# A fused decoder kernel: new engine orders in the five pipeline slots after the last first scores, sums of the last three tiles in banks of their own, row scatters at other points

### What does this kernel compute?

```python
x = layernorm(x + softmax((x @ K.T) * scale) @ V)            # 512 shared keys, scale per sequence
q, k, v = rope(x @ Wq), rope(ctx @ Wk), ctx @ Wv             # 16 heads of 8
score = where(mask == 0, -1e4, q @ k.T / sqrt(8))
x = layernorm(x + softmax(score) @ v @ Wo + bo)
probs = softmax(x @ router_W + router_b); top1 = argmax(probs)
y = relu(x @ W1[top1] + b1[top1]) @ W2[top1] + b2[top1]
out = layernorm(x + probs[top1] * y)
```

### What does the change do?

In the slots without a, the transposes and sums of the tiles no longer share one bank pair: the attention sums and output projection of tiles 13, 14 and 15 go to `ps_s`, `ps_pt` and `ps_s`. A tile's transposes therefore no longer wait for the second sum of the tile ahead of it, and in the slot of the last r they stand before the output projection. The filler matmul (`keep_warm`) that opened each of slots 16 to 18 is made once, in slot 18. On VectorE the subtraction of the largest score stands behind the rotary products in slot 16 and ahead of the second sum in slot 17; in the other slots with a the order is as it was. The choice and the placing of batch 1 stand at other points of slots 17 and 18, the placing reads the ranks from PSUM without ScalarE's copy, and ScalarE makes that batch's exponentials at the start of slot 18. On GpSimd the scatters of batch 0 stand ahead of the second norm's root in the slots with a, and behind the rotary sum and the root in those without; the five scatters of batch 1 are put into slots 18 (three) and 19 (two), where all five stood in slot 19. The rest of the diff moves VectorE's statements, unchanged, into named functions, left out here.

```diff
@@ -212,9 +212,17 @@
         ps_x2t = ps_p[:, 2 * P:3 * P]
         ps_sc = psum("ps_sc", [P, 2 * BANK])
         ps_bt = psum("ps_bt", [P, 2 * BANK])
-        ps_ov = ps_bt[:, 0:P]
-        ps_os = ps_bt[:, P:2 * P]
-        ps_wo = ps_bt[:, 2 * P:2 * P + D]
+        out_home = {NT - 3: ps_s, NT - 2: ps_pt, NT - 1: ps_s}
+
+        def ps_ov(t):
+            return out_home.get(t.index, ps_bt)[:, 0:P]
...
-                into, total = ps_pt[:, 0:n * E], ps_pt[:, n * E:(n + 1) * E]
+                home = ps_sc if b == NB - 2 else ps_pt
+                into, total = home[:, 0:n * E], home[:, n * E:(n + 1) * E]
...
+            def transpose_scores(r):
+                pe.wait_ge(sd_ready, r.done)
+                if 0 < r.index <= NT - 3:
+                    pe.wait_ge(r2_ready, r.index)
+                for h in range(HPAIR):
+                    mm = nc.tensor.transpose(ps_bt[:, h * P:(h + 1) * P],
+                                             sd_sb[r.place][:, 2 * h:2 * h + 2, :].rearrange("p h k -> p (h k)"),
+                                             ident)
+                    if h % CG == CG - 1:
+                        mm.then_inc(bt_ready, 1)
+
             def slot(a, p, q, r, w, c):
                 ranked = [b for b in range(NB - 1) if c and c.index == BATCHES[b][1]]
-                if not a and r:
-
-                    pe.wait_ge(s_scaled, NT)
-                    keep_warm(1, ps_s[:, :])
+                if r and not q:
+
+                    pe.wait_ge(bt_copied, r.index * 2)
+                    keep_warm(1, ps_bt[:, 0:BANK])
...
                 for b in ranked:
-                    if a:
+                    if b == 0:
                         wait_before(pe, r1_ready, a)
                         rank(b)
...
+                if r and not q:
+                    transpose_scores(r)
+                for b in ranked:
+                    if b:
+                        rank(b)
                 if w:
 
                     pe.wait_ge(ao_ready, w.done)
-                    nc.tensor.matmul(ps_wo, ao[:, :], w_o[:, :], start=True, stop=True).then_inc(wo_ready, 1)
+                    nc.tensor.matmul(ps_wo(w), ao[:, :], w_o[:, :], start=True, stop=True).then_inc(wo_ready, 1)
...
-                    for b in ranked:
-                        pe.wait_ge(rank_copied, b + 1)
+                    if 0 in ranked:
+                        pe.wait_ge(rank_copied, 1)
...
                 if c:
                     pe.wait_ge(x2t_copied, c.done)
+                    if not a:
+                        pe.wait_ge(v_copied, q.done if q else NT)
                     if not q:
-                        pe.wait_ge(v_copied, NT)
                         wait_before(pe, log_copied, c)
                     nc.tensor.matmul(ps_log, x2t[:, :], r_w[:, :], start=True, stop=True).then_inc(log_ready, 1)
-                for b in ranked:
-                    if not a:
-                        pe.wait_ge(r1_ready, NT)
-                        rank(b)
-                if r:
-                    pe.wait_ge(sd_ready, r.done)
-                    if w:
-                        pe.wait_ge(r2_ready, w.done)
-                    for h in range(HPAIR):
-                        mm = nc.tensor.transpose(ps_bt[:, h * P:(h + 1) * P],
-                                                 sd_sb[r.place][:, 2 * h:2 * h + 2, :].rearrange("p h k -> p (h k)"),
-                                                 ident)
-                        if h % CG == CG - 1:
-                            mm.then_inc(bt_ready, 1)
+                if r and q:
+                    transpose_scores(r)
...
                 if r:
 
                     pe.wait_ge(v_copied, r.done)
+                    if r.index == NT - 3:
+                        pe.wait_ge(s_scaled, NT)
+                    if r.index == NT - 2:
+                        pe.wait_ge(r1_ready, NT)
+                    if r.index == NT - 1:
+                        pe.wait_ge(r2_ready, NT - 2)
...
+            def values(q):
+                if q.index == 0:
+                    act.wait_ge(setup_done, SETUP)
+                act.wait_ge(v_ready, q.done)
+                wait_before(act, bo_ready, q, 2)
...
                 for b in ranked:
                     if a:
                         copy_rank(b)
+                    else:
+                        exp_logits(b)
...
+                if q and not a:
+                    values(q)
                 if r:
...
-                if q:
-                    if isinstance(q.index, int) and q.index == 0:
-                        act.wait_ge(setup_done, SETUP)
-                    act.wait_ge(v_ready, q.done)
+                if q and a:
                     if c:
                         act.wait_ge(log_copied, c.done)
-                    wait_before(act, bo_ready, q, 2)
-                    for m in range(2):
-
-                        rows = slice(m * S, (m + 1) * S)
-                        cp = nc.scalar.copy(
-                            vz[q.place][rows, :, :].rearrange("p a (g c) -> p a g c", g=2)[:, :, :, m * HD:(m + 1) * HD],
-                            ps_v[rows, :].rearrange("p (n g j d) -> p n j g d", n=2, g=2, d=HD))
-                    cp.then_inc(v_copied, 1)
+                    values(q)
...
-                    if not a:
-                        copy_rank(b)
-                    exp_logits(b)
+                    if a:
+                        exp_logits(b)
 
...
             def slot(a, p, q, r, w, c):
...
+                    largest_scores(q)
+                if w and q and not p:
+                    subtract_largest(q)
                 if w:
...
+                    second_sum(w)
+                if q and a:
+                    subtract_largest(q)
                 if w:
...
+                    second_moments(w)
                 if p:
...
+                    rope_products(p)
+                if q and p and not a:
+                    subtract_largest(q)
+                if c and c.index == BATCHES[NB - 2][1]:
+                    dve.wait_ge(rank_ready, NB - 1)
+                    place(NB - 2, ps_sc)
                 if c:
...
+                    add_router_bias(c)
+                if c and c.index == BATCHES[NB - 2][1] - 1:
+                    dve.wait_ge(log_copied, BATCHES[NB - 2][1])
+                    choose(NB - 2)
                 if w:
...
+                    normalise2(w)
                 if a:
...
+                    first_sum(a)
                 for b, (lo, hi) in enumerate(BATCHES[:-1]):
...
+                    if b == 0 and c and c.index == hi - 1:
                         dve.wait_ge(log_copied, hi)
                         choose(b)
...
+                    if b == 0 and c and c.index == hi:
                         dve.wait_ge(rank_copied, b + 1)
                         place(b, rank_sb[b])
                     if c and c.index == hi + 1:
@@ -997,24 +1073,47 @@
                     pool.wait_ge(x1_ready, p.done)
                     nc.gpsimd.tensor_tensor(x1b[:, bass.ts(p.index, D)], x1[p.place][:, :], bo_bc[:, :],
                                             ALU.add).then_inc(x1b_ready, 1)
-                if w:
-                    root(mv2[:, 1:2], ve2, var2_ready, ve2_ready, rstd2, rstd2_ready, w)
-                if p:
-                    pool.wait_ge(rope_ready, p.done)
-                    wait_before(pool, sc_ready, p, 2)
-                    nc.gpsimd.tensor_tensor(qkt[p.place][:, :], rope_cs[:, 0:2 * P], rope_cs[:, 2 * P:4 * P],
-                                            ALU.add).then_inc(qk_ready, 1)
+                if a:
+                    scatter_slot(c)
+                    if w:
+                        root2(w)
+                    if p:
+                        rope_sum(p)
+                else:
+                    if p:
+                        rope_sum(p)
+                    if w and w.index < NT - 1:
+                        root2(w)
+                    scatter_slot(c)
+                    if w and w.index == NT - 1:
+                        root2(w)
+                    if c and c.index == BATCHES[NB - 2][1]:
+                        pool.wait_ge(placed, NB - 1)
+                        pool.wait_ge(gated, NB - 1)
+                        for t in range(LATE[0], LATE[1]):
+                            scatter(t)
+                    if c and c.index == BATCHES[NB - 2][1] + 1:
+                        for t in range(LATE[1], LATE[2]):
+                            scatter(t)
+
+            LATE = (BATCHES[NB - 2][0], BATCHES[NB - 2][0] + 3, BATCHES[NB - 2][1])
+
+            def root2(w):
+                root(mv2[:, 1:2], ve2, var2_ready, ve2_ready, rstd2, rstd2_ready, w)
+
+            def rope_sum(p):
+                pool.wait_ge(rope_ready, p.done)
+                wait_before(pool, sc_ready, p, 2)
+                nc.gpsimd.tensor_tensor(qkt[p.place][:, :], rope_cs[:, 0:2 * P], rope_cs[:, 2 * P:4 * P],
+                                        ALU.add).then_inc(qk_ready, 1)
+
```

(111 more changed lines are left out.)

49 lines of the change are left out of this document (8 added, 41 removed).

### What did one profiled run look like?

One profiled execution on the slowest core, in us unless ns is written; L12 is line 12 of the kernel. 1 busy time (PEld: TensorE's weight loads), 2 busy tenths in 40 slices (PEclk: granted clock), 3 DMA queues, 4 the chain that ended last, 5 costly groups with the idle time before them and its releaser, 6 DMA issues.

```text
span 236.8 us, 6720 instructions
## 1 busy us (share of the span) xinstructions
PE 206.0 (87%) x2213; PEld 150.6 (64%) x2213; DVE 173.9 (73%) x558; ACT 120.6 (51%) x361; POOL 89.1 (38%) x161
## 2 busy tenths in 40 slices
PE   6899899999999999999977999894368999999940
PEld 1364467568568658757836585463233999999930
DVE  0176687897888879878968897676660799999960
ACT  2224455455465456455563572434222788888720
POOL 1024432343252252243232644541571045445551
PEclk9999999999999999999997999978559999999985
DMA  4832776774297221221220000000013620011000
GB/s 146 251 101 68 207 230 191 206 197 133 78 227 127 84 60 29 84 68 32 72 69 18 25 17 23 27 25 0 24 48 89 140 66 30 29 44 32 30 17 0
DMA packets 25809, 19.79 MB, mean 84 GB/s; under 512 B 6679, under 2 KB 20764, under 8 KB 25776
## 3 DMA queue, kind: packets, MB, share of 16 engines
q1 hardware_dynamic: 24528, 17.25, 27.4%
q0 software_dynamic: 1248, 2.12, 2.8%
HBM read 15.70 MB, written 4.10 MB: 84 GB/s over the span
## 4 chain that ended last, share of the span: by engine, by line
PE 62%; DVE 8%; issue 7%; POOL 7%; DMA 5%; ACT 4%; SPq 3%; POOLq 0%; ACTq 0%; DVEq 0%
PE ps_sc L593 9%; PE ps_sc L405 7%; PE ps_s L446 6%; PE ps_bt L537 4%; PE ps_bt L582 4%; PE ps_pt L545 4%; DMA scale_bc<-in_x_scale 4%; PE ps_p L470 3%; SPq L332 3%; POOL pages L1022 3%; PE ps_bt L503 3%; PE ps_bt L556 2%; PE ps_s L582 2%; PE ps_pt L512 2%; PE ps_pt L582 2%
## 5 line engine op out<-in xcount | busy, mean ns | idle before, releaser
L983 POOL TENSOR_SCALAR ve<-mv 128x1 f32<-128x1 f32 x32 | 6.1, 191 | 79.4 <-DVE mv L788 53.2
L1028 POOL DMA_INDIRECT out<-res,xs x23 | 22.3, 970 | 31.2 <-DVE res L968 29.7
L773 DVE TENSOR_REDUCE sc_max<-ps_sc 128x16 f32<-128x1024 f32 x16 | 19.6, 1223 | 13.7 <-PE ps_sc L405 13.6
L634 ACT ACTIVATE p_sb<-s_sb,s_nmax 128x512 f32<-128x512 f32 x16 | 11.5, 721 | 31.8 <-DVE s_nmax L752 31.8
L682 ACT ACTIVATE kbd<-qkt,cst 128x128 f32<-128x128 f32 x64 | 20.4, 390 | 9.2 <-POOL qkt L1005 9.2
L593 PE MATMUL ps_sc<-w_sb,ht_sb 128*128 x184 | 24.5, 276 | 0.2 <-issue 0.2
L405 PE MATMUL ps_sc<-kbd,qkt 32*64 32x256 f32 x256 | 21.1, 398 | 3.6 <-ACT kbd L682 1.6
L659 ACT ACTIVATE pbt<-ps_bt 128x512 f32<-128x512 f32 x32 | 17.5, 595 | 12.2 <-PE ps_bt L537 12.2
L593 PEld LDWEIGHTS ps_sc<-w_sb,ht_sb 128*128 128x128 f32 x184 | 22.4, 192 | 0.4 <-issue 0.4
L933 DVE TENSOR_SCALAR ht_sb<-ps_bt,near 128x128 f32<-128x128 f32 x46 | 13.9, 343 | 9.1 <-PE ps_bt L582 9.1
L446 PE MATMUL ps_s<-kt_sb,xt 128*128 128x512 f32 x32 | 18.7, 668 | 1.2 <-DMA scale_bc<-in_x_scale 1.1
(11 more groups left out here) (138 smaller groups left out, 479.2 us busy)
## 6 DMA issues: line engine op xcount, KB each, us to landing
scale_bc<-in_x_scale SPq DMA_DIRECT2D x32, 128.0 KB, 3.2
near_sb<-in_w SPq DMA_DIRECT2D x8, 256.0 KB, 2.9
w_sb<-in_w SPq DMA_DIRECT2D x8, 256.0 KB, 3.8
pages<-blank SPq DMA_DIRECT2D x1, 1495.0 KB, 10.3
xs<-pages SPq DMA_DIRECT2D x23, 65.0 KB, 2.0
xt<-in_x_t SPq DMA_DIRECT2D x16, 64.0 KB, 2.0
xk<-in_x_tok SPq DMA_DIRECT2D x16, 64.0 KB, 2.2
ct<-in_ctx_t SPq DMA_DIRECT2D x16, 64.0 KB, 1.9
```

The costliest lines, as they stand in the source:

```text
L773: nc.vector.tensor_reduce(sc_max[:, :], ps_sc[:, :].rearrange("p (h k) -> p h k", k=S), AX.X, ALU.max).then_inc(scmax_ready, 1)
L1028: pool.indirect_dma_start(out, bass.IndirectOffsetOnAxis(xs[done.index][:, D:D + 1].bitcast(U32), 0), res[done.place][:, :], None, bounds_ ...
```

### What were the times without the change?

| what | value |
|---|---|
| time, median of 3 runs (lowest to highest) | 241.43 us (240.7 to 241.51) |
| the profiled execution: its own time | 238.71 us |
| its span in the trace | 236.8 us |
| mean granted TensorE clock | 0.941 |
| busy: PE, DVE, ACT, POOL | 87%, 73%, 51%, 38% |
| chain that ended last: PE, DVE, issue, POOL, DMA, ACT | 62%, 8%, 7%, 7%, 5%, 4% |

### Faster or slower?

The edit saved 1.6% of the run time.

| | before | after |
|---|---|---|
| time, median (lowest to highest), 4 runs each | 241.09 us (240.7 to 241.51) | 237.06 us (236.82 to 237.71) |
| the profiled execution: time, span | 238.71, 236.8 us | 236.82, 235.0 us |
| mean granted clock | 0.941 | 0.943 |
| busy PE, DVE, ACT, POOL | 206.0, 173.9, 120.6, 89.1 us | 202.2, 173.7, 120.3, 89.7 us |

The ratio after to before is 0.9842, 95% interval 0.9809 to 0.9876, so 3.0 to 4.6 us faster. The two spans differ by only 1.8 us: the execution traced before was itself 2.4 us under its median. Two executions further down, of 238.2 and 244.42 us, lay over 1.5% above the fastest of their kernel and are left out of the ratios.

A forecast was written before the change was run, and what follows sets the result against it. No engine full between about 141 and 181 us: the last tile's latency, then a line of GpSimd scatters, sets the time. About 3.5 us to the last places plus 1.1 gives 4.6, less 0.5 leaves 4.1: 237.3 us, between 235.0 and 239.9.

The forecast's parts named there:

- 2.4 of the 4.6 us: GpSimd's new order: 1.33 us for the root of tile 15's first norm and 1.1 us for the last scatters.
- about 1.6: Moved subtractions: rotary products no longer behind one of 1.21 us; tile 15's own before the second sum, about 0.4.
- 0.6 to 1.0: Batch 1's choice fills VectorE's wait for a root, placing skips ScalarE's copy and exponentials: estimated 0.6 to 1.0 us.
- VectorE's idle time of 1.33 us: Root of tile 15's first norm stood behind two scatters; moving the scatters ahead was to remove VectorE's 1.33 us wait.
- The last three then start at the places: Five of eight final scatters gone earlier; last one's start 2.6 us after the places instead of 3.7, another 1.1.
- The deduction of 0.5 us: Two filler matmuls go; if TensorE's clock falls sooner, short matmuls on the chain take longer: 0.5 us taken off.

### Why the prediction came out right, and where its steps did not

The kernel took 237.06 us where 237.3 was predicted, against 241.09 before (ratio 0.9842, interval 0.9809 to 0.9876). The cause holds in its main part: the end is set by the last tile handed from engine to engine, and the time came from VectorE's order in the three slots behind the last first scores. GpSimd's order, which was to bring 2.4 of the 4.6 us, brought nothing. The steps were off in both directions, and that the number came within 0.3 us is in good part luck: the last scatter came 3.26 us earlier where 4.6 were forecast, and the traces show only 2.1 us up to the end. Lengths are counted from M, VectorE's computation of the moments of the last tile's first norm, and "the last places" are the start of the instruction that ends the placing of the last batch: 31.68 us from M before, 28.59 after.

- The main cause: VectorE. With everything but TensorE's part undone, M to the last places took 32.96 us; moving the subtraction of the largest scores (behind the rotary products in one slot, ahead of the second sum in the next) made it 30.13, and moving the choice and placing of router batch 1 made it 28.45. That is 2.83 and 1.68 us. In timed runs the same three kernels had ratios to before of 1.0027, 0.997 and 0.9877. The prediction had about 1.6 and 0.6 to 1.0. The routing was sized too low: it named one wait of VectorE for a root, and the choice and the placing filled two, of 0.92 us each. The waits for ScalarE's copy of the ranks and its exponentials (0.16 and 0.51 us before) went too, but they were absent with the routing at its old points already.
- TensorE's part (own banks, two fillers fewer, transposes at new points, with ScalarE's copy of the values moved) was taken to change little beside the clock. Alone it made the stretch 1.28 us longer in the one trace (the timed ratio, 1.0027, has an interval that includes 1). The clock fell to 0.50 in 154 to 158 us there. With the subtraction moved as well it stayed at 1.00, and no such loss is seen. Less this loss the subtraction is worth 2.83 - 1.28 = 1.55 us, close to the 1.6 of the prediction. That the clock is the cause of the loss is likely and not isolated, and so is the part of the order in the fall.
- The prediction counted VectorE's idle time of 1.33 us, for the root of the last tile's first norm behind two scatters, as a gain in full. The wait went (1.26 us from M to that norm instead of 2.68), but not all its worth arrived: the next maximum on VectorE needs TensorE's scores. In the kernel before, with GpSimd's list alone exchanged, the maximum came 3.04 us from M both times, and 0.39 us were gained at the last tile's subtraction; with the rest of the change it was 0.96. The prediction read who ended the wait, and did not ask what the next instruction would then wait for.
- "The last three then start at the places, 2.6 us to the last one's start instead of 3.7: another 1.1." This is the step that failed. The last scatter started 3.72 us behind the start of the places instead of 3.89, a gain of 0.17 (by the prediction's count, from their end, 3.54 instead of 3.71). Before, the five others ran while VectorE was still placing, so that the first of the last three started 1.35 us behind the places. After, GpSimd came out of 3.69 us of idle time and started it 0.95 us behind them, and it was long (1.49 us to the next instead of 1.27). And it has a price that the prediction left out. Three of the five, put into the slot before, stand ahead of the last tile's root, for which VectorE then waits 2.03 us instead of 0.90. With all five left in the later slot the last places came 0.95 us and the last scatter 0.86 us earlier, at a ratio of 0.9783 (0.9736 to 0.983, which overlaps a little with the 0.9809 to 0.9876 of the kernel after).
- GpSimd's new order as a whole is worth 0.04 us to the last scatter (32.35 from M without it, 32.31 with it), where 2.4 were counted on. Made alone in the kernel before, it gave a ratio of 1.0013 (0.9985 to 1.004). The Trainium skill, in "PSUM — Partial Sum Buffer", section "Engine vs sequencer instructions", says that GpSimd's queue is strict FIFO. The trace agrees: the root, whose input was written by 163.32, started at 164.53, right behind the third scatter.
- The deduction of 0.5 us for a clock that falls sooner was put in the wrong place. On the last tile's way the clock was no worse than before (1.00 in 150 to 160 us; the kernel before had 0.54 there in one trace and 1.00 in the other, with the last places at the same length from M). Early in the expert stage it fell to 0.50 for 2 us, which it had not done, and that stage took 56.2 us instead of 55.3. Of eight traces only one other, of the kernel before with GpSimd's new order, had such a fall, and its stage took 56.2 too; the other six took 55.2 to 55.3. These two are the traces with three scatters put early, and the two in which TensorE was idle 0.88 us ahead of the first page's transpose, where the others had at most 0.46. That the fall is the cause of the longer stage, and the scatters' order that of the fall, was not isolated. If so, GpSimd's new order costs about 0.9 us there.

The traces do not account for the whole of the 4.0 us between the medians. From M to the end of the span it was 95.0 and 95.1 us in the two traces of the kernel before and 92.9 in the one of the kernel after, which is 2.1 us; ahead of M they show next to no gain (between the first norms of tiles 13 and 15 VectorE took 21.60, 21.59 and 21.51 us). The four timed executions of the kernel before took 240.7 to 241.51 us, the two traced ones 238.71 and 239.41, and 32 timed later 237.47 to 240.6. What made the four longer is not found, and whether the kernel after would lie 4 us or nearer 2 us below the later ones was not measured.

### What carries over to other kernels?

When several small moves are made around one latency chain, price each at the next wait behind it, not at the wait it removes: an idle time that one engine ended may only pass to another. Work put early into an idle engine's list is free only if nothing on the chain stands behind it there: three scatters of 1.3 us each, moved out of a line in which they cost 0.2 us, held a root up by 1.1 us. Count lengths in a trace from an event just ahead of the change; those repeated to 0.03 us here while whole executions of one kernel spread over 3 us.

### What did the runs show of the hardware?

- TensorE's clock can differ between two executions of one kernel at the same point: in the kernel before it was 0.54 in 154 to 156 us in one trace and 1.00 in the other, after the same waits of TensorE (0.34 and 0.46 us in the one, 0.34 and 0.45 in the other). So one trace does not tie a fall to an order. With TensorE's part of the change alone, TensorE waited 1.29 us for ScalarE, and from 152 us on the clock was 0.58, 0.50 and 0.50 in stretches of 2 us; 8 transposes took 1.95 us, where at full clock they took 1.07. In the four traces with the subtraction moved there was no fall in 150 to 160 us.
- A scatter of 128 rows holds GpSimd for 0.97 to 1.21 us, one every 1.27 in a row, and the first after 3.69 us of idle time starts 0.95 us behind the start of the instruction that it waited for. From the last scatter's start the chain that ended last has 2.46 us until its data were in HBM (2.30 before). The Trainium skill, in "DMA: Bandwidth & Descriptors", section "Anatomy of one DMA — SWDGE (gpsimd) path", gives a fixed cost of about 2.0 us plus the bytes, an estimate of 2.15 us for 65 KB, and calls the making of descriptors small and variable. The total is near the trace; the share of GpSimd is not small here, about 1 us in each scatter, and the measurement decides.
